# Three of the first batch's row scatters ahead of the last tile's first norm, and that batch's gates a group sooner

**Profiler page.** How to read it: one execution, slowest core, us unless ns; L and a number is a source line. 1 busy time by engine, 2 the same in 40 slices (tenths; PEclk the granted TensorE clock), 3 DMA queues, 4 the chain that set the end, 5 groups by cost and what they waited for, 6 DMA issues and landing times.

```text
span 652.7 us, 9115 instructions
## 1 busy us (share of the span) xinstructions
PE 509.4 (78%) x2615; PEld 407.5 (62%) x2615; DVE 417.5 (64%) x1183; ACT 370.5 (57%) x736; POOL 296.8 (45%) x366
## 2 busy tenths in 40 slices
PE   4775779898989898988567598899998988978300
PEld 2654567777777777877445476677886766766200
DVE  4829788888878787387432258867675667654214
ACT  4244646656666564345130455888887777976204
POOL 0223644353635443244776103877203784125745
PEclk9566988979888989669686799999999998989755
DMA  7033516060506050040111444588776898897532
GB/s 244 24 117 105 186 34 212 10 212 9 195 10 210 11 192 28 4 146 1 41 42 54 156 149 141 196 258 293 255 257 226 223 259 232 213 233 218 161 122 104
DMA packets 37632, 94.41 MB, mean 145 GB/s; under 512 B 9984, under 2 KB 10464, under 8 KB 36208
## 3 DMA queue, kind: packets, MB, share of 16 engines
q1 hardware_dynamic: 33488, 85.31, 41.8%
q0 software_dynamic: 4096, 8.53, 4.2%
HBM read 67.93 MB, written 32.95 MB: 155 GB/s over the span
## 4 chain that ended last, share of the span: by engine, by line
PE 47%; DVE 14%; POOL 13%; issue 8%; ACT 8%; DMA 8%; SPq 1%; DVEq 0%; ACTq 0%; POOLq 0%
PE ps L982 5%; PE ps L422 5%; PE ps L424 4%; PE ps L423 4%; DMA stage<-w_split 3%; PE ps L920 3%; PE ps L888 3%; POOL xs L1908 3%; POOL x_sorted L1889 2%; ACT x L637 2%; PE ps L1120 2%; PE ps L909 2%; POOL y_back L1896 2%; PE ps L1117 2%; DVE acc L1443 2%
## 5 line engine op out<-in xcount | busy, mean ns | idle before, releaser
L1889 POOL DMA_INDIRECT x_sorted<-x,pos x64 | 63.6, 993 | 21.4 <-issue 18.5
L1693 DVE TENSOR_TENSOR x_lo<-acc,x_hi 128x512 fp32r<-128x512 f32 x60 | 41.1, 687 | 45.3 <-ACT x_hi L1350 45.3
L422 PE MATMUL ps<-wst,stage 128*128 128x512 f32 x120 | 51.8, 432 | 13.6 <-DMA stage<-w_split 13.6
L1443 DVE SCALAR_TENSOR_TENSOR acc<-raw,convw_sb,acc 128x512 f32<-128x512 f32 x72 | 58.1, 809 | 6.5 <-ACT raw L1216 5.2
L637 ACT ACTIVATE x<-x,shiftln,rstdln 128x128 f32<-128x128 f32 x80 | 32.9, 488 | 36.7 <-POOL shiftln L631 36.7
L424 PE MATMUL ps<-wst,stage 128*128 128x512 f32 x120 | 48.6, 405 | 0.0
L423 PE MATMUL ps<-wst,stage 128*128 128x512 f32 x120 | 48.6, 405 | 0.0
L982 PE MATMUL ps<-Wu_sb,h 128*128 128x128 f32 x256 | 44.3, 326 | 2.7 <-DVE h L1557 2.7
L1346 ACT ACTIVATE acc<-ps,bsel 128x512 f32<-128x512 f32 x60 | 42.2, 703 | 6.9 <-PE ps L424 6.9
L982 PEld LDWEIGHTS ps<-Wu_sb,h 128*128 128x128 f32 x256 | 39.0, 231 | 7.0 <-DVE h L1557 3.5
L1896 POOL DMA_INDIRECT y_back<-xT_sb,dc x32 | 31.4, 982 | 25.4 <-DMA dc<-y_where 17.2
(11 more groups left out here) (282 smaller groups left out, 1548.4 us busy)
## 6 DMA issues: line engine op xcount, KB each, us to landing
stage<-w_split SPq DMA_DIRECT2D x60, 512.0 KB, 5.0
w_split<-wst SPq DMA_DIRECT2D x8, 1024.0 KB, 10.3
xg<-x_sorted SPq DMA_DIRECT2D x30, 264.0 KB, 4.2
x_sorted<-in_pad SPq DMA_DIRECT2D x6, 1056.0 KB, 8.5
rows<-decay_rows SPq DMA_DIRECT2D x8, 512.0 KB, 5.4
y_compact<-z SPq DMA_DIRECT2D x11, 256.0 KB
y_back<-z SPq DMA_DIRECT2D x9, 256.0 KB, 2.3
wraw<-in_w1T SPq DMA_DIRECT2D x8, 256.0 KB, 9.2
```

The costliest lines, as they stand in the source:

```text
L422: pe.matmul(dst, a_hi, b_hi, start=start, stop=False)
L1443: s_tap.inc(V.scalar_tensor_tensor(out=a, in0=raw[:, i, k:k + TILE], scalar=convw_sb[:, i, k:k + 1], in1=a, op0=ALU.mult, op1=ALU.add))
L1693: V.tensor_tensor(h1_lo[i], h1[i], h1_hi[i].bitcast(F32), ALU.subtract).then_inc(s_hlo, 1)
L1889: L.indirect_dma_start(xs_d[b][:, :], bass.IndirectOffsetOnAxis(ap=pos[b][:, k, c:c + 1], axis=0), x3[b][:, c, :], None).then_inc(s_scat, 16)
```

**Old kernel.**

- median of 3 runs: 649.37 us (644.84, 649.37, 651.16)
- the profiled execution's own time, and its span: 654.42 us, 652.7 us
- TensorE busy: 509.4 us (78%)
- VectorE busy: 417.5 us (64%)
- ScalarE busy: 370.5 us (57%)
- GpSimd busy: 296.8 us (45%)
- scatters, L1889 (both batches): 64, 993 ns each, 63.6 us busy, 21.4 us idle before them
- chain that ended last, by engine: PE 47%, DVE 14%, POOL 13%, issue 8%, ACT 8%, DMA 8%
- x_sorted scatters' share of that chain: 2%

**Task.**

```python
x = _layernorm(x + mamba2(x))               # ln1: projection, causal conv, scan, gate, output projection
x = _layernorm(x + dense_gated_adapters(x)) # ln2: 8 experts of 64, top-2 gates, all computed
x = _layernorm(x + linear_attention(x))     # ln3: (x W_q^T) x^T x, over one sequence
# the last part routes each token to 2 of 8 experts:
p = softmax(x @ router_w.T); w, e = top_k(p, 2); w = w / (sum(w) + 1e-9)
for e in range(8):
    out = out + w_e[:, None] * (relu(x @ w1[e].T + b1[e]) @ w2[e].T + b2[e])
x = _layernorm(x + out)                     # ln4
```

**Patch.** VectorE does the sorter's steps 30 to 36 in group 5 of round 8 (before: group 6) and its steps 37 to 41 in group 6 (before: group 7). ScalarE issues the sorter's two exponentials at the end of group 5 (before: group 6). GpSimd issues scatters 0 to 2 in group 7 of round 8 (before: 0 to 7), 3 to 7 behind ln1 of the last tile in group 1 of round 9 (before: 8 to 12), 8 to 11 in group 3 (before: 13 to 16), and 12 to 31 in group 6 (before: 17 to 31). No operation is added or removed.

```diff
@@ ScalarE, ahead(i, g) @@
-                if (i, g) == (NT, 6):
+                if (i, g) == (NT, 5):
                     sorter_act(act, 0)
@@ VectorE, ahead(i, g) @@
-                for _ in range({(NT, 0): 1, (NT, 1): 4, (NT, 2): 6, (NT, 3): 6, (NT, 5): 12, (NT, 6): 7, (NT, 7): 5, (NT + 1, 2): 5, (NT + 1, 3): 3}.get((i, g), 0)):
+                for _ in range({(NT, 0): 1, (NT, 1): 4, (NT, 2): 6, (NT, 3): 6, (NT, 5): 19, (NT, 6): 5, (NT + 1, 2): 5, (NT + 1, 3): 3}.get((i, g), 0)):
                     next(sort0, None)
                     yield
@@ GpSimd, ahead(i, g) @@
-                at = {(NT, 7): (0, 8), (NT + 1, 1): (8, 13), (NT + 1, 3): (13, 17), (NT + 1, 6): (17, 32)}.get((i, g))
+                at = {(NT, 7): (0, 3), (NT + 1, 1): (3, 8), (NT + 1, 3): (8, 12), (NT + 1, 6): (12, 32)}.get((i, g))
                 if at:
                     scatter(0, *at)
```

**After the run.** The edit cost 0.53% of the run time.

The kernel takes 653.19 us (median of 22 runs, 648.28 to 657.8) against 650.05 us before (median of 22, 644.84 to 655.79). The ratio is 1.0053, 95% interval 1.0028 to 1.0077: slower by 0.5%, some 1.8 to 5.0 us. The ratios in this document are worked out from the single runs, and are not quotients of the two medians beside them. Single executions spread over 9.5 and 11 us, so the two profiled spans say nothing of it; the one after is even shorter.

A forecast was written before the change was run, and what follows sets the result against it. GpSimd's order was taken as the bound: of 5.5 us of waiting, later statistics (about 317) and 41.6 us with 29 scatters left 0.3 us, ln2 at about 358.6 instead of 358.93. Forecast: no change, 649.0 us, 80% range 645.5 to 651.5.

The forecast's parts named there:

- GpSimd's queue bounds the stage: Where the change acts, GpSimd's order sets the time; the last tile's norm starts 5.5 us after its statistics, behind eight scatters.
- the scatters are only moved: On GpSimd, 29 scatters instead of 24 follow the norm's start, at 1.26 us each: 41.6 us instead of 35.3.
- the statistics slip by 1 to 2 us: Last tile's ln1 statistics come at about 317 instead of 315.35, as ScalarE issues the exponentials ahead of tile 5's scaling.
- the prediction's own sum: On GpSimd, statistics at 317 plus 41.6 us end at 358.6, where the last tile's ln2 starts, instead of 358.93.
- slower case: Exponentials hold ScalarE and TensorE back 3 us or more, last scatter ends at 360 or later: about 651.5 us.
- VectorE could not make the operand of the exponentials sooner: On VectorE, the operand of the sorter's exponentials, which ran at 306.35, cannot be ready much sooner.
- Within 1%: The whole kernel's time stays within 1% of the time before, chance 0.87.
- block 0's later load does not matter: Block 0's load starts 2.4 us later but lands in time; its first transpose ran some 9.7 us behind the last scatter.

**Why the prediction was wrong.**

Times "into the stage" are counted, in one execution of each kernel, from the statistics of tile 5's ln2, an unchanged instruction just ahead of the change; the stage ends with the first matmul of the expert phase. Points in time such as 312.34 are those of the profiled execution of the changed kernel.

**The cause.** The change made the kernel 0.5% slower (653.19 us against 650.05, ratio 1.0053, interval 1.0028 to 1.0077), and in the stage its two halves do that only together. Taking the gates' steps and the exponentials a group sooner delays the last tile's ln1 statistics by 4.92 us. Issuing three scatters instead of eight ahead of that norm leaves five more, 6.3 us of GpSimd's time, to be issued behind it. With eight scatters ahead, the delay is hidden under them: with the gates sooner and the old split the norm started 0.3 us sooner than before, and the kernel took 650.15 us (ratio 0.9998, interval 0.9958 to 1.0038). With three ahead and the gates at their old place the norm started 5.4 us sooner, the expert phase 1.63 us sooner, and the kernel took 649.22 us: not slower, and faster by the interval (ratio 0.9955, 0.9922 to 0.9989), though the medians are only 0.3 us apart. With both, GpSimd was idle for 6.19 us and then had the longer list to do. The norm started 0.51 us sooner, the five scatters took 6.3 us, and the 2.77 us for which GpSimd had before stood waiting for the ln2 statistics were used up, so the expert phase began 3.05 us later.

**That GpSimd's queue bounds the stage, and that the scatters are only moved: right.** The prediction put 41.6 us between the start of the last tile's ln1 norm and its ln2, with 29 scatters between them. The whole change measured 41.63 us, the new split alone 41.87, and the change with only the exponentials put back 41.89. In all three GpSimd, and not the ln2 statistics, was what came last. The Trainium skill (PSUM — Partial Sum Buffer, Engine vs sequencer instructions) says that the queues of ScalarE, VectorE and GpSimdE are strict FIFO. The trace agrees twice: GpSimd's ln2 started 3.0 us behind its ready statistics, and ScalarE stood 3.74 us at an exponential with other work ready behind it.

**That the statistics slip by 1 to 2 us, to about 317: this step failed.** They slipped by 4.92 us, from 14.72 to 19.64 us into the stage. In the frame of the kernel before that is 320.3 and not 317. With that number the prediction's own sum gives its slower case: a norm at about 320.4, plus 41.6, is 362.0 against 358.93, or 3.1 us more. That VectorE could not make the operand of the exponentials sooner was right: they ran 6.09 us into the stage in both kernels. Three things were left out of the 1 to 2 us:

- The exponentials were set ahead of tile 5's scaling alone. The diff puts them at the end of group 5, and ScalarE's second pair of ReLUs belongs to group 6, so ScalarE waits from 304.72 on with 1.25 us of ReLUs and the scaling still to do. The scaling began 3.30 us later than before (7.77 against 4.47); about 1.1 of these are the ReLUs between the exponentials and it (309.00 to 310.14).
- Five sorter steps that need the exponentials now stand ahead of the last tile's `xs` on VectorE. With the exponentials alone put back behind the scaling, the output projection still started 1.6 us late and the statistics came 2.8 us late; that kernel took 651.26 us (ratio 1.0018, interval 0.9986 to 1.0049). In the whole change this delay is not added to the first: the projection's operand was made at 312.34, and the projection started at 314.45, behind TensorE's work on the late scaling.
- TensorE's clock. The projection started 3.64 us late, and the other 1.29 us are its own length: 3.34 us for the 16 matmuls that took 2.05. TensorE had been idle for 5.63 us, and the granted clock of the next 6.2 us was 0.55, near the lower of its two levels (0.50, 1.2 GHz); while the projection ran it was 0.56, and 1.00 in the kernel before. The Trainium skill (TensorE: Matmul & The Clock Gate, What's actually happening) tells of a gate that sets the array's clock by how busy it has recently been. The trace agrees: the clock was 1.00 while TensorE was busy ahead of the pause and 0.50 in the first 2.6 us behind it.

**The range.** It ran from 645.5 to 651.5 us and was missed. Its upper end was the slower case at 2 us above the median of three runs, 649.37, which is less than the 3 us that the same case costs by the same sum; the median of 22 runs before is 0.7 us higher still. The slower case, the exponentials holding the engines back by 3 us or more, was named as the strongest rival and is what happened. It got too small a share of the range. Within 1%, the likeliest case, did hold.

**That block 0's later load does not matter: right.** The load started 5.75 us later in the stage than before, and not 2.4 us. It was issued at 365.41, 2.35 us behind the last scatter's start and 5.6 us ahead of its first transpose (8.3 us before), and the transpose followed at once on the matmuls ahead of it. The loads from `x_sorted` took 4.1 us from issue to landing in the median.

**What to carry to other kernels.**

Filler work ahead of a wait is not only a delay, it also hides one: before filler is moved behind an instruction, look at when that instruction's operand will come with everything else that the change does, and not when it came before. A small instruction that is placed sooner on an in-order engine is to be priced by the wait for its operand plus all ready work that stands behind it, read from the engine's own list group by group. If that starves TensorE, add what its next matmuls lose by the lower clock.

**What the runs showed of the hardware.**

- A late start of TensorE cost more than its lateness. With a pause of 5.63 us and then 12 small matmuls ahead of them, the 16 matmuls of the output projection (L920) took 3.34 us (granted clock 0.56) and, with the old split, 3.11 us (0.61). With pauses of 2.31 and 0.74 us ahead, these 12 matmuls between them, they took 2.05 us (1.00); with pauses of 2.31 and 2.32 us, in the change with the exponentials put back, 2.56 us (0.77). There a delay of VectorE by 1.6 us so became a delay of the statistics by 2.8 us.
- An indirect DMA of 128 rows of 528 bytes kept GpSimd busy for 0.96 us and the next started 0.30 us later, over 20 in a row (the first of them took 1.08 us). At that rate 32 of them are 40 us of GpSimd's time.
